# Attention sums: weighting of rows on GpSimd, running sums on DVE, sums written out in straight code

### What does this kernel compute?

```python
msg = ft[src] * a[:, :, None]                 # row of 256, one weight per head
rst = segment_sum(msg, dst, num_segments=N)
...
out = segment_sum(w[:, :, None] * h[src], dst, num_segments=n_nodes)
```

### What was edited?

In the attention sums GpSimd multiplies the rows by their weights (`weigh`), in the order of the groups, and DVE only adds. All the loops over groups in `sum_edges` become straight code: each engine has its own list of slots `tau`, with no loop registers. On SyncE slot `tau` holds load(tau+2) and then store(tau-3). The wait for free rows starts with the fifth group instead of being fed in advance.

```diff
-                    in_slots(sp, EG, ([(load, 0)] if index is None else []) + [(store, 4)], ahead)
+                    def load(g):
+                        u = g % ahead
+                        if g >= ahead:
+                            sp.wait_ge(rows_free, g - ahead + 1)
+                        sp.dma_start(rows[:, u, :, :], by_edge(source)[:, g * GE:(g + 1) * GE, :]).then_inc(landed[u], 16)
+                    def store(g):
+                        s = g % 2
                         sp.wait_ge(run_full, g + 1)
+                        sp.dma_start(by_edge(sums[0:EP, :])[:, g * GE:(g + 1) * GE, :], run[:, s, :, :]).then_inc(stored[s], 16)
+                    if index is None:
+                        for g in range(2):
+                            load(g)
+                    for tau in range(taus):
+                        if tau + 2 < EG and index is None:
+                            load(tau + 2)
+                        if 0 <= tau - 3 < EG:
+                            store(tau - 3)
...
+                def weigh(pool, g):
+                    u = g % ahead
+                    pool.wait_ge(landed[u], per_group * (g // ahead + 1))
+                    nc.gpsimd.tensor_tensor(
+                        rows[:, u, :, :].rearrange("p j (h c) -> p j h c", h=heads),
+                        rows[:, u, :, :].rearrange("p j (h c) -> p j h c", h=heads),
+                        weights_of[:, :, g * GE:(g + 1) * GE].rearrange("p h j -> p j h")[:, :, :, None].broadcast_to([P, GE, heads, D // heads]),
+                        ALU.mult).then_inc(scaled, 1)
...
+                    for tau in range(taus):
+                        if tau < EG and index is not None:
+                            gather(tau)
+                        if tau < EG and heads:
+                            weigh(pool, tau)
...
-                        if heads:
-                            dve.wait_ge(landed[u], per_group * (k + 1))
-                            st.then(nc.vector.tensor_tensor(
...
-                                ALU.mult))
-                        else:
-                            dve.wait_ge(scaled, g + 1)
-                        if reused(turn(k, u)):
-                            dve.wait_ge(stored[s], 16 * turn(k, u))
+                    def add_up(g):
+                        u, s = g % ahead, g % 2
+                        dve.wait_ge(scaled, g + 1)
+                        if g >= 2:
+                            dve.wait_ge(stored[s], 16 * (g // 2))
                         for j in range(GE):
                             prev = run[:, s, j - 1, :] if j else run[:, 1 - s, GE - 1, :]
                             st.then(nc.vector.scalar_tensor_tensor(
...
                         dve.sem_inc(run_full, 1)
                         dve.sem_inc(rows_free, 1)
-                    in_slots(dve, EG, [(add_up, 0)] if factor_col is None else [(factor, 0), (add_up, 1)], ahead)
+                    for tau in range(taus):
+                        if tau < EG and factor_col is not None:
+                            factor(tau)
+                        if 0 <= tau - 1 < EG:
+                            add_up(tau - 1)
```

More of the change, by code:

```diff
@@ L1006, in sum_edges, with by_edge @@
                 lead_in, lead_stored = ph.gather_sem("lead_in"), ph.gather_sem("lead_stored")
-                sums_v = sums[0:EP, :].rearrange("(p t) c -> p t c", p=P)
+                per_group = 16 * GE if index is not None else 16
                 half = EG // 2
-                def turn(k, u):
-                    return 2 * k + u // 2
+                taus = EG + 4
                 block = ph.block()
+                def by_edge(array):
+                    return array.rearrange("(p t) c -> p t c", p=P)
@@ L1015, in _, with gather @@
                 @block.gpsimd
                 def _(pool):
[L1017 to L1025, removed]
+                    def gather(g):
+                        u = g % ahead
+                        if g >= ahead:
+                            pool.wait_ge(rows_free, g - ahead + 1)
+                        for j in range(GE):
+                            c = g * GE + j
+                            nc.gpsimd.indirect_dma_start(
+                                out=rows[:, u, j, :], out_offset=None, in_=source,
+                                in_offset=bass.IndirectOffsetOnAxis(ap=index[:, c:c + 1], axis=0)).then_inc(landed[u], 16)
@@ L1039, in _ @@
                 def _(sp):
[L1040 to L1047, removed]
-                        sp.wait_ge(run_full, g + 1)
-                        sp.dma_start(sums_v[:, bass.ds(g * GE, GE), :], run[:, s, :, :]).then_inc(stored[s], 16)
@@ L1051, in _ @@
-                    in_slots(sp, EG, ([(load, 0)] if index is None else []) + [(store, 4)], ahead)
+                    def load(g):
+                        u = g % ahead
+                        if g >= ahead:
+                            sp.wait_ge(rows_free, g - ahead + 1)
+                        sp.dma_start(rows[:, u, :, :], by_edge(source)[:, g * GE:(g + 1) * GE, :]).then_inc(landed[u], 16)
+                    def store(g):
+                        s = g % 2
+                        sp.wait_ge(run_full, g + 1)
+                        sp.dma_start(by_edge(sums[0:EP, :])[:, g * GE:(g + 1) * GE, :], run[:, s, :, :]).then_inc(stored[s], 16)
@@ L1052, in _ @@
+                    if index is None:
[6 more added lines that the diff above has]
+                            store(tau - 3)
                     for s in range(2):
                         sp.wait_ge(stored[s], 16 * half)
-                per_group = 16 * GE if index is not None else 16
@@ L1057, in sum_edges @@
[L1057 to L1072, removed]
+                @block.scalar
@@ new lines, in _, with scale @@
+                def _(act):
+                    def scale(g):
+                        u = g % ahead
+                        act.wait_ge(landed[u], per_group * (g // ahead + 1))
+                        if factor_col is not None:
+                            act.wait_ge(factored, g + 1)
+                        for j in range(GE):
+                            last = nc.scalar.activation(rows[:, u, j, 0:D], rows[:, u, j, 0:D], ACT.Copy,
+                                                        scale=(weights_of[:, g * GE + j:g * GE + j + 1] if factor_col is None
+                                                               else factors[:, g % 2, j:j + 1]))
+                        last.then_inc(scaled, 1)
+                    for tau in range(taus):
+                        if tau < EG and not heads:
+                            scale(tau)
@@ L1074, in _ @@
                 @block.vector
                 def _(dve):
[L1076 to L1081, removed]
-                        dve.wait_ge(landed[u], per_group * (k + 1))
-                        if later(k, g):
-                            dve.wait_ge(scaled, g - 1)
-                        nc.vector.tensor_tensor(factors[:, u % 2, :], rows[:, u, :, factor_col],
-                                                weights_of[:, bass.ds(g * GE, GE)], ALU.mult).then_inc(factored, 1)
@@ L1088, in add_up @@
-                    def add_up(k, u):
-                        g, s = ahead * k + u, u % 2
-                        st = Steps(dve, chain, 1 + g * (GE + (1 if heads else 0)))
-                        if heads:
-                            dve.wait_ge(landed[u], per_group * (k + 1))
-                            st.then(nc.vector.tensor_tensor(
-                                rows[:, u, :, :].rearrange("p j (h c) -> p j h c", h=heads),
-                                rows[:, u, :, :].rearrange("p j (h c) -> p j h c", h=heads),
-                                weights_of[:, :, bass.ds(g * GE, GE)].rearrange("p h j -> p j h")[:, :, :, None].broadcast_to([P, GE, heads, D // heads]),
-                                ALU.mult))
-                        else:
-                            dve.wait_ge(scaled, g + 1)
-                        if reused(turn(k, u)):
-                            dve.wait_ge(stored[s], 16 * turn(k, u))
+                    st = Steps(dve, chain)
@@ new lines, in _, with factor @@
+                    st.then(nc.vector.memset(run[:, 1, GE - 1, :], 0.0))
+                    def factor(g):
+                        u = g % ahead
+                        dve.wait_ge(landed[u], per_group * (g // ahead + 1))
+                        if g >= 2:
+                            dve.wait_ge(scaled, g - 1)
+                        nc.vector.tensor_tensor(factors[:, g % 2, :], rows[:, u, :, factor_col],
+                                                weights_of[:, g * GE:(g + 1) * GE], ALU.mult).then_inc(factored, 1)
@@ L1105, in add_up @@
                             st.then(nc.vector.scalar_tensor_tensor(
-                                run[:, s, j, :], prev, t["not_first"][:, bass.ds(g * GE + j, 1)],
+                                run[:, s, j, :], prev, t["not_first"][:, g * GE + j:g * GE + j + 1],
```

### What does the profiler show before the change?

The page is one execution under the profiler, slowest core; times in us unless marked ns, Lnnn a source line. Parts: engine busy times, 40 slices in busy tenths (PEclk is TensorE's granted clock), DMA queues, the critical chain, the costliest instruction groups (busy, mean ns, idle before and its releaser), DMA issues. The chain is left out here.

```text
span 8538.8 us, 104857 instructions
## 1 busy us (share of the span) xinstructions
PE 5299.2 (62%) x26204; PEld 4211.2 (49%) x26204; DVE 4858.6 (57%) x12539; ACT 3703.5 (43%) x7706; POOL 4251.9 (50%) x3512
## 2 busy tenths in 40 slices
PE   0892088888988899999799136200900384085077
PEld 0782066666767788888677025200800252053054
DVE  6101367777777677777411765137506794485398
ACT  0352267777777455555322025100500385254234
POOL 1747686665664455555576048740070224402677
PEclk9996599999999999999888568655955686597588
DMA  4673666666665455555465477657865785696586
GB/s 70 196 242 120 195 203 228 211 211 226 213 226 197 173 196 188 193 194 187 155 197 194 156 241 258 201 161 255 319 212 183 274 322 196 218 340 239 190 319 247
DMA packets 709056, 1824.72 MB, mean 214 GB/s; under 512 B 154860, under 2 KB 340466, under 8 KB 708430
## 3 DMA queue, kind: packets, MB, share of 16 engines
q1 hardware_dynamic: 532030, 1556.51, 51.9%
q0 software_dynamic: 126016, 255.86, 10.7%
q10 hardware_dynamic: 50768, 9.83, 0.9%
HBM read 945.66 MB, written 884.01 MB: 214 GB/s over the span
## 5 line engine op out<-in xcount | busy, mean ns | idle before, releaser
L1821 PE MATMUL second_ps_h<-w,second_t 128*128 128x256 f32 x3136 | 714.5, 381 | 13.7 <-ACT second_t L1883 6.7
L1517 POOL DMA_INDIRECT first_got<-sums,first_xw_in x392 | 438.9, 1120 | 435.3 <-PE first_ps_t L1543 312.7
L1821 PEld LDWEIGHTS second_ps_h<-w,second_t 128*128 128x128 f32 x3136 | 583.4, 191 | 89.3 <-issue 8.9
L1796 POOL TENSOR_TENSOR second_x<-second_h3a_out,b_all 128x1024 f32<-128x1024 f32 x98 | 232.2, 2370 | 669.5 <-DVE second_x L1932 607.8
L1105 DVE SCALAR_TENSOR_TENSOR sum_run<-sum_run,not_first_d,sum_rows 128x256 f32<-128x256 f32 x588 | 284.8, 484 | 355.0 <-ACT sum_rows L1066 282.5
L1119 PE MATMUL sum_carry<-sum_run,carry_mat_d 128*128 128x256 f32 x6 | 3.7, 715 | 744.8 <-DVEq L1108 744.8
L1589 PE MATMUL first_ps_h<-wa,first_at 128*128 128x264 f32 x1568 | 396.2, 409 | 103.7 <-DVE first_x_in L1702 96.5
L1578 PE MATMUL first_ps_h<-w,first_zt 128*128 128x256 f32 x1568 | 450.4, 410 | 0.0
L1023 POOL DMA_INDIRECT sum_rows<-h3b,loc x196 | 188.3, 961 | 480.8 <-DVEq L1076 421.4
L1589 PEld LDWEIGHTS first_ps_h<-wa,first_at 128*128 128x128 f32 x1568 | 308.9, 202 | 166.5 <-DVE first_x_in L1702 72.0
L1821 PE MATMUL second_ps_h<-wp,second_tp 128*128 128x256 f32 x1568 | 363.5, 385 | 42.3 <-DVE second_h3a_out L1910 36.8
(11 more groups left out here) (445 smaller groups left out, 16681.5 us busy)
## 6 DMA issues: line engine op xcount, KB each, us to landing
sums<-sum_run SPq DMA_DIRECT2D x112, 896.0 KB, 4.0
x<-first_x_out SPq DMA_DIRECT2D x196, 512.0 KB, 6.8
first_xw_in<-xw SPq DMA_DIRECT2D x98, 528.0 KB, 4.5
h2a<-first_h2a_out SPq DMA_DIRECT2D x98, 528.0 KB, 7.9
h2b<-first_h2b_out SPq DMA_DIRECT2D x98, 528.0 KB, 5.9
project_x<-in_x SPq DMA_DIRECT2D x98, 512.0 KB
xw<-project_rows SPq DMA_DIRECT2D x98, 512.0 KB, 3.1
first_x_in<-in_x SPq DMA_DIRECT2D x98, 512.0 KB, 5.8
```

Source lines behind the costliest of these rows:

```text
L1517: nc.gpsimd.indirect_dma_start(out=got[:, b, j, :], out_offset=None, in_=sums[:, :], in_offset=bass.IndirectOffsetOnAxis(ap=xw_in[:, b, j, ...
L1796: nc.gpsimd.tensor_tensor(x4[:, u, :, :], h3a_out[:, u % 2, :, :], b6_all[:, None, :].broadcast_to([P, GN, D]), ALU.add).then_inc(u6_done, 1)
L1821: last = nc.tensor.matmul(buf[:, j // 2, (j % 2) * D:(j % 2 + 1) * D], v[:, c, j * P:(j + 1) * P], w[:, c, :], start=c == 0, stop=c == 1)
```

### How fast was the old version?

| | before |
|---|---|
| median time | 8547.48 us |
| profiled execution, its own time | 8540.62 us |
| its span | 8538.8 us |
| DVE busy over the span | 4858.6 us (57%) |
| GpSimd busy over the span | 4251.9 us (50%) |
| second attention sum, 5744 to 5920 us: DVE busy | 137.22 of 176.00 us |
| the same stretch: GpSimd, ScalarE, TensorE busy | 0.00 us |
| the same stretch: DMA | busy share 0.85, 266 GB/s |
| gathered sum, 7900 to 8095 us: GpSimd busy | 138.43 of 195.00 us |

### Did it help?

Change in run time: +3.7%.

The changed kernel takes 8868.07 us (median of 4 runs, 8866.08 to 8876.15); run beside it, the kernel before took 8545.33 us. The ratio is 1.0374, with a 95% interval of 1.0362 to 1.0386: slower, by 323 us. The profiled execution's span is 8864.2 us.

What follows compares the result with a forecast made beforehand. Adds and store landing were to alternate in the attention sums: 11.1 us per group against 6.78, 4.3 us more over some 80 groups, +340 us. Forecast 8880 us, range 8740 to 8990.

Steps and rivals of the forecast that it cites:

- Main cause: Attention sums, SyncE: load(tau+2) issues before store(tau-3), so adds and store landing alternate; 4.3 us more per group.
- Landing: Attention sums: the store's landing, which the next adds wait for, takes about 6.3 us of each group.
- The landing of 2.0 us: Strongest way to not slower: the store lands in 2.0 us with no other pair in flight; group near 6.8 us.
- the adds: Attention sums, DVE: the adds take about 4.1 us of each group.
- issue and wake-up: Attention sums: the load ahead of the store and wake-ups take about 0.7 us of each group.
- the forecast 11.1: Attention sums: time per group in us, from adds, load ahead with wake-ups, and landing, against 6.78 before.
- GpSimd's weighting disappears inside this wait: Attention sums: GpSimd's weighting, about 4.15 us per group, is hidden in the wait for the store's landing.
- The gathered sums ... I count nothing: Gathered sums: order kept, no loads on SyncE, gathers already unrolled; no time counted.
- the 4.15 us worked out: Attention sums, GpSimd: weighting 1792 elements takes about 4.15 us, beside the adds, and is not the longest.

### Why was the prediction right, and where its sum was not?

The forecast was 8880 us with a range of 8740 to 8990; measured were 8868.07 us. The direction and the cause were right. The total is closer than its terms, and that is luck: misses of both signs offset each other.

- **Main cause: right.** The prediction said that SyncE now issues a load that waits for the adds of one group ahead of the store of an earlier group, so that the next adds must sit out that store's landing. The profile shows it: DVE waited for the store 46 times, 376.3 us in all, in two of the three attention sums, where it was 5 times and 6.4 us. Putting the store before the load, and nothing else, brought the kernel from 8868 to 8536.69 us. Delaying the store by one slot in the kernel before, and nothing else, brought that from 8542 to 8920.45 us. The order of two DMA issues decides the sign of the result; with the weighting back on DVE and the order left as changed the kernel still took 8787.12 us.
- **Landing: mis-sized.** The prediction took 6.3 us for the store's landing, "a little under 7.2, since the previous pair has drained". It measured 7.5 us: the previous pair had landed, and the landing was no shorter than the 7.2 us of before. In the changed kernel it goes with the 896 KB load issued 0.37 us ahead of the store: 15 stores behind a load landed after 7.4 to 7.6 us, the last four of the same sum, with no load ahead, after 3.5 to 3.6 us. No run changed this alone. The landing of 2.0 us that would have kept the time at 8550 us did not occur, not even without a load. With 1.2 us more for the landing and 0.4 us more for the adds (4.46 us instead of 4.1), and issue and wake-up at 0.6 us instead of 0.7, a steady group took 12.55 us instead of the forecast 11.1, and the three attention sums lost about 381 us instead of 340. The mean over a stage's 28 groups is 11.4 us (318.8 us), as the first groups and the last ones do not wait.
- **"GpSimd's weighting disappears inside this wait": wrong.** GpSimd's multiplication waited for its load and started about 2 us before the adds, which waited for the store (5892.96 and 5895.14 us), so its 3.24 us reach about 1 us into the adds: seven of them took 4.46 us, where they take 3.61 us with GpSimd idle. With the weighting back on DVE the kernel gained 81 us, although DVE then did more work; 64 us of it lie in the attention sums, about 0.8 us for each of 84 groups, and the rest is spread over other stages. In the kernel with the store first an add, 485 ns in the median, took up to 3527 ns; that one began at 6525.9 us, together with a GpSimd multiplication of 3.24 us, and ended 0.3 us after it. Of those in the stretch shown of that kernel the first took 1.28 us and also ended 0.3 us after the multiplication then running (which ended at 5870.09 us). With the weighting back on DVE an add took at most 486 ns. No run shows what holds such an add up.
- **"The gathered sums ... I count nothing": wrong by about 80 us, the other way.** Straight code in place of loops gave a gain outside the attention sums. The stage behind the first gathered sum has the same code in both kernels, yet ended about 80 us earlier. Making ScalarE's loop straight in the kernel before, and nothing else, gave the same end of that stage (2682.9 us) and 8465.60 us in all. In the loop version ScalarE stood still there 12 times, up to 5.4 us and 59 us in all, waiting for nothing that the profile shows, and the instruction queue moved 88 packets; in the straight one it moved 30, and those stalls are gone. The kernel with the store of g-5, which keeps its loops, has 88 packets, 12 such stalls of 56.7 us in all and its last start at 2763.4 us. Shown is that ScalarE's straight code alone brings the gain, and that packets and stalls go down with it; what the stalls waited for, no run shows.

The sum of the measured parts is 381 us lost in the attention sums less about 80 us won behind the first gathered sum, or 301 us of the 323; some 9 us more are the last two gathered sums, whose gathers now span 251.2 and 250.8 us where they spanned 246.7 and 246.8 (why, no run here shows), and the rest is spread over other stages. The weighting on GpSimd costs about 80 us under either order of the stores, 64 to 74 us of it in the attention sums; with both it and the order undone the straight code alone is 1.2% faster than the kernel before (8456.91 us).

### What carries over to other kernels?

In the changed kernel a store stood behind the load issued ahead of it on SyncE: its own adds had ended at 5887.06 us, and it was issued at 5900.17 us, behind a load that waited for adds ending at 5899.60 us. That order alone was worth 331 us. For every slot, write down which event each issue needs, and see that none that is already due stands behind one that is not. Moving the weighting off DVE to GpSimd bought nothing here: DVE's adds were held up beside it (up to 3527 ns instead of 485). After such a move, look for adds far above their median beside GpSimd's instructions. And a change of a loop's code can move the time of a later stage that it does not touch (here by about 80 us), so compare the ends of all stages before a difference is put down to the one that was edited.

### What did the runs show of the hardware that was not expected?

- A GpSimd multiplication of 128 x 1792 elements took 3.24 us, less than the 4.15 us worked out from another stage's 2.37 us for 1024 elements, and a DVE add beside such a multiplication took up to 3527 ns, where the median is 485 ns.
- The store of 896 KB took as long to land with nothing but its own load in flight (7.5 us) as with pairs following each other every 6.78 us (7.2 us); with nothing else of SyncE's in flight it took 3.5 us.
- The stage behind the first gathered sum took about 80 us longer in the kernel before, and ScalarE's busy time does not show it (1258.7 us there from 1060 to 2770 us, 1259.4 us with its earlier loop made straight from 1060 to 2690 us): it appears as 59 us of ScalarE's waits with no releaser, which the other has none of, and beside it stand 88 packets of the instruction queue against 30.
